# A graph network on one core: node statistics of the last stage taken in the second edge stage, one mask wholly on ScalarE, last stage in tiles of 1,024 nodes

**Trace summary.** How to read it: one execution, slowest core, us unless ns; L and a number is a source line. 1 busy time by engine, 2 the same in 40 slices (tenths; PEclk the granted TensorE clock), 3 DMA queues, 4 the chain that set the end, 5 groups by cost and what they waited for, 6 DMA issues and landing times. The chain is left out here.

```text
span 3493.5 us, 112179 instructions
## 1 busy us (share of the span) xinstructions
PE 2824.0 (81%) x41360; PEld 2036.2 (58%) x41360; DVE 2902.3 (83%) x7825; ACT 2680.0 (77%) x6427; POOL 2580.5 (74%) x2030
## 2 busy tenths in 40 slices
PE   3799989888988888888886687787777787776766
PEld 2677777777777777777775344344434444343665
DVE  5688888888888888888874688888888888886998
ACT  3688888888888888888884577777777777775776
POOL 7777777777777777777773678888888888886332
PEclk9899999999999999999997899999999999998788
DMA  7644444444444444444443333333333333333787
GB/s 262 182 85 84 84 85 85 86 86 83 85 84 84 84 84 85 83 82 85 82 81 53 76 41 41 41 41 41 40 41 41 41 41 40 41 41 44 261 296 269
DMA packets 356660, 311.77 MB, mean 89 GB/s; under 512 B 61884, under 2 KB 315601, under 8 KB 355896
## 3 DMA queue, kind: packets, MB, share of 16 engines
q0 software_dynamic: 150528, 128.58, 26.2%
q1 hardware_dynamic: 203054, 180.37, 17.1%
q10 hardware_dynamic: 2954, 1.61, 0.2%
HBM read 156.06 MB, written 128.47 MB: 81 GB/s over the span
## 5 line engine op out<-in xcount | busy, mean ns | idle before, releaser
L499 POOL DMA_INDIRECT hg<-in_x,gather_idx x784 | 816.9, 1042 | 238.9 <-issue 237.0
L1492 PE MATMUL psum<-w_rel,hTs 128*128 128x512 f32 x784 | 408.4, 646 | 143.4 <-DVE own_sc L952 106.9
L532 POOL DMA_INDIRECT hg<-x,g_idx x392 | 391.5, 999 | 129.7 <-issue 129.7
L1492 PE MATMUL psum<-w_rel,hTd 128*128 128x512 f32 x784 | 393.1, 625 | 111.2 <-DVE own_sc L952 84.6
L1132 ACT COPY k_blk<-psum 32x1024 f32<-32x1024 f32 x392 | 393.5, 1004 | 42.5 <-PE psum L1326 34.9
L1119 ACT COPY a_blk<-a_turned 32x1024 f32<-32x1024 f32 x392 | 408.9, 1043 | 9.5
L515 POOL DMA_INDIRECT x<-summed,s_rows x196 | 324.6, 1656 | 104.8 <-issue 51.9
L515 POOL DMA_INDIRECT x<-summed_b,s_rows x196 | 324.3, 1655 | 102.4 <-issue 47.9
L549 POOL DMA_INDIRECT agg<-summed,s_idx x196 | 315.6, 1610 | 77.9 <-issue 56.5
L549 POOL DMA_INDIRECT agg<-summed_b,s_idx_b x196 | 315.0, 1607 | 70.8 <-issue 59.4
L1492 PEld LDWEIGHTS psum<-w_rel,hTs 128*128 128x128 f32 x784 | 139.9, 198 | 332.3 <-DVE own_sc L952 147.2
(11 more groups left out here) (203 smaller groups left out, 7993.8 us busy)
## 6 DMA issues: line engine op xcount, KB each, us to landing
m_dense<-m_strip SPq DMA_DIRECT2D x1568, 32.0 KB
agg<-b_self SPq DMA_DIRECT2D x98, 256.0 KB
x<-in_x SPq DMA_DIRECT2D x20, 1250.0 KB
hg<-in_x,gather_idx POOLq DMA_INDIRECT x784
k_blk<-x SPq DMA_DIRECT2D x28, 448.0 KB, 3.7
a_blk<-x SPq DMA_DIRECT2D x28, 448.0 KB, 3.9
hg<-x,g_idx POOLq DMA_INDIRECT x392, 2.6
own_sc<-agg SPq DMA_DIRECT2D x14, 448.0 KB, 4.6
```

The costliest lines, as they stand in the source:

```text
L499: nc.gpsimd.indirect_dma_start(hg[:, 2 * J * v + s, :], None, x, bass.IndirectOffsetOnAxis(ap=gather_idx[:, b, s:s + 1], axis=0)).then_inc ...
L532: nc.gpsimd.indirect_dma_start(hg[:, J * q + j, :], None, x1, bass.IndirectOffsetOnAxis(ap=g_idx[:, J * q + j:J * q + j + 1], axis=0)).the ...
L1492: last = nc.tensor.matmul(y[:, 512 * a:512 * (a + 1)], r_T[u][:, P * j:P * (j + 1)], w_rel[:, 4 * a:4 * (a + 1), :].rearrange("p r o -> p ...
```

**Timings so far.**

| | us |
|---|---|
| median of 3 runs | 3499.92 |
| the profiled execution's own time | 3495.38 |
| its span | 3493.5 |
| first load of `agg` in the last stage issued at | 3226.31 |
| busy over the span: VectorE (DVE) | 2902.3 (83%) |
| TensorE (PE) | 2824.0 (81%) |
| ScalarE (ACT) | 2680.0 (77%) |
| GpSimd (POOL) | 2580.5 (74%) |

**Computes.**

```python
h = jnp.maximum(_layernorm(x), 0.0)
x = x + attention_messages(h, edges, edge_type_3)      # first edge stage; its result is x1
h = jnp.maximum(_layernorm(x), 0.0)
hr = jnp.einsum('nd,rdo->rno', h, weight)              # 8 relations
msg = hr[edge_type_8, src]
agg = jax.ops.segment_sum(msg, dst, num_segments=50000)
x = x + relu(agg + h @ self_loop_weight + bias)        # the last stage, over all nodes
```

**Change tried.** The second edge stage now also reads all of `x1`, 256 KB with each edge tile, and VectorE takes the mean and variance of these 4 x 128 nodes (`node_stats`) and keeps them in a table (`node_keep`). VectorE's half of the mask of product 2 goes to ScalarE, which now makes all eight pieces of it. Behind the second edge stage ScalarE takes the reciprocal deviation of all nodes in two instructions and VectorE the bias in one. The last stage has 49 tiles of 1,024 nodes in place of 56 of 896; it takes no statistics, GpSimd has no part in it, and of the eight 128-wide pieces of a tile ScalarE normalises six and VectorE two. The ReLU moves from the normalising to the copy of the turned tile. The loops of VectorE and ScalarE in this stage are written out. Cut to its core:

```diff
-NT = 7
+NT = 8
...
+        node_x = sb("node_x", [P, 4, J, D])
+        node_parts = sb("node_parts", [P, J, 6])
+        node_mv = sb("node_mv", [P, 2, J, 2])
+        node_table = sb("node_table", [P, NB, J, 2])
+        node_logs = sb("node_logs", [P, NB * J])
+        node_rstd = sb("node_rstd", [P, NB * J])
+        node_nbias = sb("node_nbias", [P, NB * J])
...
+            def node_load(b, q):
+                taken, = counts(sp, J * (b - 3))
+                if is_past(b, 4):
+                    sp.wait_ge(node_part, taken)
+                sp.dma_start(node_x[:, q], x1[bass.ds(b * (P * J) - P * J * (q % 2), P * NT), :].rearrange(
+                    "(p k) d -> p k d", k=NT)[:, J * (q % 2):J * (q % 2 + 1), :]).then_inc(node_arrived[q], 16)
+            for b in range(4):
+                node_load(b, b)
+            with sp.Fori(4, NB - 5, 4) as b:
+                for q in range(4):
+                    node_load(b + q, q)
+            for b in range(NB - 2, NB):
+                node_load(b, b % 4)
...
-                nc.gpsimd.tensor_tensor(rstd[:, part], var_e[:, part], minus_half[:, part], ALU.pow
-                                        ).then_inc(s.rstd, 1)
...
-            def node_moments(s, n, u):
-                v = u % 2
-                dve.wait_ge(s.loaded[u], n * 2 + 16 - 2 * u)
-                if is_past(n, 2):
-                    dve.wait_ge(s.bias, n - 1)
-                for k in range(NT):
-                    nc.vector.bn_stats(stats[:, NT * v + k, :], n_x[u][:, k, :]).then_inc(s.stats, 1)
...
             def rel_add_up(b, u, j):
-                dve.wait_ge((masked_even, masked_odd)[j % 2], J // 2 * b + j // 2 + 1)
-                if j % 2 == 0:
-                    dve.wait_ge(masked_even_b, J // 2 * b + j // 2 + 1)
+                dve.wait_ge((masked_even_b, masked_odd)[j % 2], J // 2 * b + j // 2 + 1)
+                if j == 0:
+                    dve.wait_ge(masked_even, b + 1)
                 if j == 0 and is_past(b, 2):
                     dve.wait_ge(sum2_psum, b - 1)
                 nc.vector.tensor_reduce(r_sel[u][:, j, :], r_picked[j][:].rearrange("p (o r) -> p o r", r=R),
                                         AX.X, ALU.add).then_inc(selected, 1)
+            def node_stats(b, q):
+                come, here = counts(dve, b * 4 + 16 - 4 * (q % 4), J * (b + 1))
+                dve.wait_ge(const_pool, CONSTS)
+                dve.wait_ge(node_arrived[q % 4], come)
+                for j in range(J):
+                    nc.vector.bn_stats(node_parts[:, j, :], node_x[:, q % 4, j, :]).then_inc(node_part, 1)
+                dve.wait_ge(const_pool, CONSTS)
+                dve.wait_ge(node_part, here)
+                if is_past(b, 2):
+                    dve.wait_ge(node_kept, b - 1)
+                for j in range(J):
+                    nc.vector.bn_aggr(node_mv[:, q % 2, j, :], node_parts[:, j, :]).then_inc(node_moments, 1)
+            def node_keep(b, q):
+                dve.wait_ge(node_moments, J * (b + 1))
+                nc.vector.tensor_copy(node_table[:, bass.ds(b, 1)].rearrange("p b j s -> p (b j s)"),
+                                      node_mv[:, q % 2].rearrange("p j s -> p (j s)")).then_inc(node_kept, 1)
             def rel_body(b, q):
...
                     rel_mask(b, u, 0)
+                if exists(b - 1):
+                    node_keep(b - 1, q + 3)
                 if exists(b - 1):
                     rel_add_up(b - 1, 1 - u, 3)
                 if exists(b + 2):
...
                     rel_stage(b + 1, 1 - u)
                 if exists(b):
                     rel_add_up(b, u, 0)
-                    rel_mask(b, u, 2)
                 if exists(b + SETS):
                     gather2_rows(b + SETS, q)
                 if exists(b):
...
                     row_affine(b + 2, u)
                 if exists(b):
                     rel_add_up(b, u, 2)
+                if exists(b):
+                    node_stats(b, q)
...
+            dve.wait_ge(node_kept, NB)
+            dve.wait_ge(node_scale, 1)
+            nc.vector.scalar_tensor_tensor(node_nbias[:], node_table[:, :, :, 0].rearrange("p b j -> p (b j)"), -1.0,
+                                           node_rstd[:], ALU.mult, ALU.mult).then_inc(node_bias, 1)
+            def normalise(n, u):
+                dve.wait_ge(rows_in[u], 16 * (n // 8 + 1))
+                if n >= 2:
+                    dve.wait_ge(nT_psum, n - 1)
+                for k in range(ON_ACT, NT):
+                    last = nc.vector.tensor_scalar(l_h[n % 2][:, k, :], n_x[u][:, k, :],
+                                                   node_table[:, 2 * n + k // J, k % J, 0:1],
+                                                   node_rstd[:, NT * n + k:NT * n + k + 1],
+                                                   ALU.subtract, ALU.mult)
+                last.then_inc(h_part, 1)
             def finish(n, u):
                 r = l_sum[u % 4]
-                dve.wait_ge(pair_in[u % 4], n * 4 + 16 - 4 * (u % 4))
+                dve.wait_ge(pair_in[u % 4], 16 * (n // 4 + 1))
                 dve.wait_ge(nself_psum, n + 1)
                 nc.vector.tensor_tensor(r, n_self_ps(u % 2), r, ALU.add).then_inc(self_added, 1)
                 dve.wait_ge(self_added, n + 1)
                 nc.vector.scalar_tensor_tensor(r, r, 0.0, n_x[u], ALU.max, ALU.add).then_inc(out_ready, 1)
-            def last_body(n, u):
-                node_body(third, n, u)
-                if exists(n - 4, NN):
-                    finish(n - 4, (u + 4) % 8)
-            for n in range(8):
-                last_body(n, n)
-            with dve.Fori(8, NN - 7, 8) as n:
-                for u in range(8):
-                    last_body(n + u, u)
-            for n in range(NN, NN + 4):
-                last_body(n, n % 8)
+            for n in range(NN + 4):
+                if n < NN:
+                    normalise(n, n % 8)
+                if n >= 4:
+                    finish(n - 4, (n - 4) % 8)
         @block.scalar
-            def normalise(s, n, u, h):
-                v = u % 2
-                act.wait_ge(s.bias, n + 1)
-                for k in range(NT):
-                    nc.scalar.activation(h[:, k, :], n_x[u][:, k, :], ACT.Relu,
-                                         scale=rstd[:, NT * v + k:NT * v + k + 1],
-                                         bias=nbias[:, NT * v + k:NT * v + k + 1]).then_inc(s.h, 1)
...
-                for q in range(0 if j % 2 == 1 else R // 2, R):
+                for q in range(R // 2 if j == 0 else 0, R):
                     last = nc.scalar.activation(by_rel[:, q], (ps_a, ps_b)[j % 2][:, D * q:D * (q + 1)], ACT.Copy,
                                                 scale=hot[u][:, j, q:q + 1])
                 last.then_inc((masked_even_b, masked_odd)[j % 2], 1)
...
+            act.wait_ge(node_kept, NB)
+            nc.scalar.activation(node_logs[:], node_table[:, :, :, 1].rearrange("p b j -> p (b j)"), ACT.Ln,
+                                 bias=eps_col[:]).then_inc(node_log, 1)
+            act.wait_ge(node_log, 1)
+            nc.scalar.activation(node_rstd[:], node_logs[:], ACT.Exp, scale=-0.5).then_inc(node_scale, 1)
+            act.wait_ge(node_scale, 1)
+            act.wait_ge(node_bias, 1)
+            def turned(n):
+                act.wait_ge(nT_psum, n + 1)
+                if n >= 2:
+                    act.wait_ge(nself_psum, n - 1)
+                nc.scalar.activation(n_T[n % 2][:, 0:NT * P], n_T_ps(n % 2), ACT.Relu).then_inc(nT_ready, 1)
+            def normalise(n, u):
+                act.wait_ge(rows_in[u], 16 * (n // 8 + 1))
+                if n >= 2:
                     act.wait_ge(nT_psum, n - 1)
-                    if is_past(n, 4):
-                        act.wait_ge(nself_psum, n - 3)
-                    nc.scalar.copy(n_T[v][:, 0:NT * P], n_T_ps(v)).then_inc(nT_ready, 1)
-                if exists(n, NN):
-                    if is_past(n, 2):
-                        act.wait_ge(nT_psum, n - 1)
-                    normalise(third, n, u, l_h[v])
-            for n in range(8):
-                last_body(n, n)
-            with act.Fori(8, NN - 7, 8) as n:
-                for u in range(8):
-                    last_body(n + u, u)
-            for n in range(NN, NN + 2):
-                last_body(n, n % 8)
+                for k in range(ON_ACT):
+                    last = nc.scalar.activation(l_h[n % 2][:, k, :], n_x[u][:, k, :], ACT.Identity,
+                                                scale=node_rstd[:, NT * n + k:NT * n + k + 1],
+                                                bias=node_nbias[:, NT * n + k:NT * n + k + 1])
+                last.then_inc(h_ready, 1)
+            for n in range(NN + 2):
+                if n >= 2:
+                    turned(n - 2)
+                if n < NN:
+                    normalise(n, n % 8)
...
                 if exists(n, NN):
-                    pe.wait_ge(third.h, NT * (n + 1))
```

(96 more changed lines are left out.)

**Forecast.** The prediction took GpSimd to bound the second edge stage, with ScalarE's slack just used up, and transfers to bound the last stage: 3500 + 10 - 25 - 5 = 3480 us, range 3455 to 3504.

**Effect.** Change in run time: +2.1%.

The changed kernel takes 3567.76 us in the median of 4 runs (3563.83 to 3572.52), the one before 3497.11 us (3491.68 to 3500.09). The ratio is 1.0208, with a 95% interval of 1.0194 to 1.0221: slower by 71 us. The profiled execution took 3568.64 us, its span is 3566.8 us.

The account below looks back on a forecast made before the run.

Parts of the forecast that it names:

- GpSimd sets the pace of the second edge stage, at 12.9 us a tile: Second edge stage: four gathers and four scatters on GpSimd, 4 x 1.31 + 4 x 1.92 = 12.9 us a tile.
- VectorE takes the node statistics within its wait: Second edge stage: VectorE's net extra work of some 0.4 us fits into its 1.23 us wait for gathered rows.
- Mask 2 grows by 1.06 us on ScalarE: Second edge stage: eight mask pieces take 2.33 us, four 1.27, so everything behind them on ScalarE comes 1.06 us later.
- The ring has 1.06 us of slack, so only 0.1 us a tile is lost: Second edge stage: slack just used up; handing over and new reads add 0.1 us a tile, 98 x 0.1 = +10 us.
- the ring: Second edge stage: statistics, deviation, mask 2, copy, scatters, gathers, next tile's statistics; claimed slack 1.06 us.
- +10 us for this stage: Second edge stage: 0.1 us a tile for handing over and new reads, over 98 tiles.
- The last stage gains 25 us from being limited by its transfers and 5 from its start: Last stage: 267 us become 242, or -25 us; first tiles normalised before the scatters are done, some -5 us.
- The DMA share: Last stage: DMA engines' busy share, 86% before, estimated at 0.95 once transfers limit the stage.
- The way to the other side: Second edge stage: reads also delay gathers, costing 0.45 us a tile, 44 us against 30 gained, ending at 3514 us.

**Why the prediction was right about the last stage and wrong about the whole.**

The prediction was 3480 us, 20 us under the 3500 known then, with a range of 3455 to 3504; the kernel came out at 3568 us, 71 us slower than the kernel before. The main cause: the half mask that went to ScalarE lies on a ring of waits (statistics of the gathered rows, deviation, mask 2, copy of the sums, scatters, gathers, statistics of the next tile) that had almost no slack, and it made all 98 tiles of the second edge stage longer. With the mask alone moved in the kernel before, and nothing else changed, the kernel took 3577.58 us against 3504.74 beside it, 73 us more.

- **GpSimd sets the pace of the second edge stage, at 12.9 us a tile.** Right for the kernel before. After the change it stands idle for 1.28 us a tile ahead of the scatter that waits for ScalarE's copy of the sums, where 0.30 us is its usual pause, so it no longer does.
- **VectorE takes the node statistics within its wait.** Right as a matter of busy time: after the change it still waits 1.9 us a tile (137.6 us in 72 waits) ahead of the statistics of the gathered rows. With 94 of the 98 reads of `x1` left out the changed kernel takes 3570.25 us in place of 3567.76, so the reads were free too. But the order of its work went with a cost in another place, see below.
- **Mask 2 grows by 1.06 us on ScalarE.** Right: from the statistics to the end of the copy of the sums it was 4.06 us and is 5.16.
- **The ring has 1.06 us of slack, so only 0.1 us a tile is lost.** This is the step that failed. The 1.06 us between the end of the copy and the scatter were read as slack, with the hand-over named as something on top and put, together with the reads, at 0.1 us. But most of the 1.06 us is the hand-over itself. Where GpSimd visibly waits for that copy, 0.89 us pass from the copy's end to the scatter's start. So the slack was 1.06 - 0.89 = 0.17 us in the tile that was read (over 77 tiles of the kernel before the time from copy to scatter has a median of 0.99 us, which leaves 0.10), and 1.10 us more on the ring cost 0.93 us a tile, not 0.1. With the mask alone moved, the stage measured 0.82 us a tile more over all its tiles, and 0.91 in the 77 in its middle.
- **The term that was left out.** In the changed kernel VectorE's product `earlier` (of the search for repeated targets in a tile), which now stands behind the node statistics, starts just ahead of the second scatter of a tile, and that scatter takes 1.84 us in place of 1.58. That is 0.26 us a tile on the same ring and fits the other 24 us (104.1 with the whole change, 80.4 with the mask alone). It is read from the traces; no run moved `earlier` alone. Together: 14.08 us a tile measured, against 12.9 + 0.93 + 0.26 = 14.09. The prediction had +10 us for this stage, measured are +104.
- **It is the ring and not the load.** Copying the sums before the turned rows leaves each engine the same work, and the changed kernel then takes 3500.40 us (3504.74 for the kernel before beside it), with the second edge stage 66.5 us shorter. ScalarE was never full: 75% busy in the stage after the change.
- **The last stage gains 25 us from being limited by its transfers and 5 from its start.** Right in size: -30.6 us; the three other kernels with the new last stage take 236.7 to 238.6 us there, the two with the old one 267.2 and 271.9. The first store comes 6.2 us after the first load of `agg` (12.0 before), which is 5.9 us, and the rest is 24.7. The DMA share was put at 0.95 and reads 0.89, but the rate rose from 297 to 325 GB/s, by 9%, where the ratio of the shares had foretold 10%. That the transfers are the new limit is read from the waits for `x1`; no run changed one part of this stage alone.
- **The way to the other side.** The prediction's strongest case against itself named this very ring and put it at 0.45 us a tile for 3514 us, through gathers delayed by the reads. The place was right; the price was less than half of the 1.06 us a tile measured, and the reads had no measurable part in it.

With the mask shared again the changed kernel takes 3512.31 us against 3504.74, with VectorE busy 92% in that stage. The half mask is then off ScalarE's side of the ring, and tiles at full TensorE clock take 12.96 us, but VectorE is nearly full, TensorE waits for it, and 33 of 77 tiles run at a lowered clock and take 14.42 us. Neither placement gives the last stage's 30 us to the whole.

**What to carry to other kernels.**

The time between a producer's end and its consumer's start is not slack until the hand-over is taken off; read its length from a place in the trace where the consumer really waits for that producer. Before work is moved to an engine that shows idle time, ask which ring of waits passes through it ahead of its next output, and put that output in front of whatever nobody is waiting for. A swap of two copies took 66.5 us out of the second edge stage here, of the 104 that the change had put into it.

**What the runs showed of the hardware that was not expected.**

**Handing over from ScalarE to GpSimd's indirect DMA took 0.89 to 0.98 us.** The copy of the sums ended at 2609.85 us and the waiting scatter started at 2610.74; in the kernel with the mask alone moved, it ended at 2609.94 and the scatter started at 2610.83. The gap is 0.98 us in the tile shown of the kernel with the two copies swapped. Over 77 tiles it lies between 0.89 and 0.98 us in the changed kernel, with a median of 0.89, and it is under 0.88 us in no such tile of any of the six kernels. The page "Perfetto Trace Analysis" of the Trainium skill, section "DMA Instruction — SWDGE (GPSIMD)", lists what stands between the semaphore's last value and the descriptors of such a DMA: the instruction moves to the queue of each DSP (a processor of GpSimd) and waits there until the DSP begins. The 0.89 us agree with there being such a stretch; no run here divides it.

**A scatter that starts while VectorE is in a product of two SBUF tensors is longer.** The second scatter of a tile and the product `earlier` (0.68 us, `same` times `lower`), in one or two tiles of each of the six kernels:

| kernel | `earlier` starts, against the scatter | scatter, us |
|---|---|---|
| before | 0.01 and 0.14 later | 1.57, 1.58 |
| changed, copies swapped | 0.10 and 0.18 later | 1.58, 1.57 |
| mask alone moved | 1.52 sooner, over before it | 1.57 |
| changed | 0.30 sooner | 1.84 |
| changed, no node reads | 0.29 sooner | 1.84 |
| changed, mask shared again | 0.39 sooner | 1.75 |

The lines for the kernel before, and for the one with the mask shared again:

```profile
2614.17 1.57 POOL L549 DMA_INDIRECT agg<-summed,s_idx  x1 [0.30 <-issue]
2614.18 0.71 DVE L920 TENSOR_TENSOR earlier<-same,lower 128x512 f32<-128x512 f32 x1
```

```profile
2606.97 0.68 DVE L883 TENSOR_TENSOR earlier<-same,lower 128x512 f32<-128x512 f32 x1
2607.36 1.75 POOL L552 DMA_INDIRECT agg<-summed,s_idx  x1 [0.30 <-issue]
```

What counts is whether `earlier` is already running when the scatter begins: with 0.38 us of it left the scatter takes 0.26 us more, with 0.29 us left 0.17 more. It holds over the middle of the stage. In the changed kernel 78 second scatters begin with 0.29 to 0.39 us of `earlier` left and take 1.74 to 1.85 us; with the mask shared again 19 begin with 0.22 to 0.49 us left and take 1.67 to 1.94. Each time the scatter ends 1.44 to 1.47 us after `earlier` does, whatever was left of it. The page "SBUF — State Buffer" of the Trainium skill, section "SBUF: two separate sides", describes a pair of ports that VectorE and GpSimd share and of which the first to start keeps the other out, also for a VectorE operation with two SBUF inputs against a GpSimd operation that reads SBUF. The traces agree with that where `earlier` starts first. They do not where the scatter does: in the two upper rows of the table `earlier` starts 0.01 to 0.18 us after the scatter, is over long before it ends, and takes 0.68 to 0.71 us, where it takes 0.68 elsewhere. All of this is read from how the instructions happened to fall; no run moved `earlier` by itself.
